# Routed queues padded to 64 rows, each tile worked as two 64-row parts in two column groups of TensorE

## The chip, the cores and the metric

One core of a Trainium2 chip runs the whole program. The metric is the device time of one execution in microseconds; lower is better. TensorE is the matrix engine (PE in the rows, PEld its weight loads), VectorE is DVE, ScalarE is ACT, GpSimd is POOL, and SyncE is SP, which issues most of the DMAs.

## What is computed

The input is 2048 tokens of width 256, all in float32. Two layers follow each other. Cut to what matters here, each layer's mixture of experts is:

```python
# layer 0: 6 experts, top 2, gelu, biases;  layer 1: 14 experts, top 2, silu, a weight per expert on the normalised input
h  = act(xn @ W1[e] + b1[e])        # 256 -> 512
eo = h @ W2[e] + b2[e]              # 512 -> 256
out = sum over the token's two experts of w[e] * eo
```

Besides that there are in each layer a conditioning product, a normalisation, and a dense (layer 0) or shared (layer 1) feed-forward over all tokens. In layer 0 there is a rotation by matrix exponentials too. None of these is touched.

## The kernel before

Each token is sent to two experts, so a layer has 4096 rows of expert work. `route` finds each token's two experts and `queues` gives each row its place. The rows of one expert stand together in a DRAM tensor `queue[l]`, and each expert's part is padded with zero rows to a multiple of 128, so that a tile of 128 rows belongs to one expert. POOL scatters the rows there with indirect DMAs (`scatter`, L639), and gathers the answers back from `answer[l]` (`gather`, L664). The number of tiles is the most that the padding can need, whatever the tokens are: (4096 + 6·127) // 128 = 37 in layer 0 and (4096 + 14·127) // 128 = 45 in layer 1. All of them are always worked. `table` holds for each tile the position of its expert's weights in `units` (row 0), and a second number (row 1): the position of its biases in layer 0, of its rms weights in layer 1.

The work on a tile runs as a software pipeline (`pipeline`, L120 to L138): step k handles tile k in its first stage, tile k-1 in the next, and so on to lag 4. The first 7 steps and the last 4 are written out and the rest is a hardware loop of two steps with a branch (L135) at its end; for 37 and 45 tiles alike the loop's first step is an odd one. Each engine runs its own `routed(l)` in its own order and waits on semaphores:

- SP loads tile k from the queue (L524) once the transposes of tile k-2 are done, and stores the answer of tile k-4 (L531).
- TensorE, in this order: the first product of tile k-2 (L1476), eight matmuls of 128 weight columns on 128 rows; the two transposes of tile k (L1288); then the read of the address of the expert's weights from `table` (`unit_of`, L1464), and the second product of tile k-3 (L1492), four matmuls of 128 weight columns (the hidden rows) on 256 columns, with the expert's W2 streaming straight from `units`. A float32 matmul leaves two records and two weight loads in the trace, a transpose one.
- DVE in layer 1: reads both numbers of tile k-1 (L1151, L1156) with `value_load`, scales the expert's W1 by the rms weights into `q_w1` (two operations, L1159), copies the transposes of tile k into `q_col` (L1173), waits for the second product (semaphore `o`), copies it to `q_out` (L1184). DVE in layer 0: one read and one copy of W1 (L1154), a read and the bias add on the hidden rows (L1166), a read and the bias add on the answer (L1182).
- ACT: the gelu (L792) or silu (L796), and in layer 0 the copy of the transposes (L801).

All of `q_col`, `q_hidc`, `q_out` and `q_w1` lie in `ring`, 4096 floats on each partition. After the loop ACT's dense work, which writes `ring` as well, waits until the answers are stored.

The first layer's router has a pattern that is used below: its logits (L1332) are made in four column groups of 32 columns each, four matmuls side by side that write four quarters of the partitions.

Of the kernel before, what the change touches and what calls it, by code (L numbers as in the profile page):

```python
# [18 lines left out]
F32 = mybir.dt.float32  # L19
I32 = mybir.dt.int32  # L20
U32 = mybir.dt.uint32
ALU = mybir.AluOpType
# [21 lines left out]
RWIDE = (NT * 7, NT * 14)  # L44
# [11 lines left out]

def routed_tiles(n_experts):

    return (TOPK * T + n_experts * (P - 1)) // P


TILES = tuple(routed_tiles(e) for e in EXPERTS)
# [110 lines left out]
def two_layers(nc, x_rows, x_cols, cond, lora, rows, cols, units0, units1, eb1, eb2, gens, gens_t,  # L173
               w1c, mask1c, consts, identity2, out):
    ctx = ExitStack()
    with ctx:
# [6 lines left out]

        queue = [nc.dram_tensor(f"queue{l}", (TILES[l] * P, D), F32, kind="Internal").ap() for l in range(2)]
        answer = [nc.dram_tensor(f"answer{l}", (TILES[l] * P, D), F32, kind="Internal").ap() for l in range(2)]
# [82 lines left out]
        at = 0  # L268
        q_row = z_all[:, NT - 2:NT, :]
        v, at = cut(at, 2 * D)  # L270
        q_col = v.rearrange("p (s k t) -> p s k t", s=2, k=KC)
        v, at = cut(at, 2 * HID)
        q_hidc = v.rearrange("p (s c t) -> p s c t", s=2, c=HC)
        v, at = cut(at, 2 * D)
        q_out = v.rearrange("p (s d) -> p s d", s=2)
        v, at = cut(at, 2 * W2_AT)
        q_w1 = v.rearrange("p (s n) -> p s n", s=2)
        assert at <= 4096
# [34 lines left out]
        kron = units[:, 5, 0:P]  # L313
# [9 lines left out]
        picked = sb("picked", [P, NT, TOPK])  # L323
        small_e = sb("small_e", [P, 4, 16])
# [139 lines left out]
        def _(sp):  # L464
# [23 lines left out]
            def zero_queue(l):  # L488
                sp.dma_start(queue[l].rearrange("(n p) d -> p n d", p=P),
                             (zeros, zeros1)[l].unsqueeze(1).broadcast_to([P, TILES[l], D])).then_inc(s_qzero[l], 16)  # L490

# [23 lines left out]
            def routed(l):  # L515
# [17 lines left out]
                pipeline(sp, TILES[l], STORE_LAG, step)  # L533
# [14 lines left out]
            sp.wait_ge(L[0].o, TILES[0])  # L548
            sp.wait_ge(L[0].oc, TILES[0])
# [38 lines left out]
        def _(pool):  # L588
# [64 lines left out]
            def gather(l):  # L653
                y = L[l]
                for s in range(2):
                    pool.wait_ge(y.ostore[s], 16 * ((TILES[l] + 1 - s) // 2))
                if l == 0:
                    pool.wait_ge(y.oc, TILES[0])
# [24 lines left out]
        def _(act):  # L683
# [99 lines left out]
            def routed(l):  # L783
                y = L[l]

                def step(st):
                    if st.has(HID_LAG):
                        s, t = st.slot(HID_LAG), st.tile(HID_LAG)
                        hid = q_hidc[:, s, :, :].rearrange("p c t -> p (c t)")
                        if l == 0:  # L790
                            act.wait_ge(y.hb, t + 1)
                            nc.scalar.activation(hid, hid, ACT.Gelu).then_inc(y.ha, 1)  # L792
                        else:
                            act.wait_ge(y.h, t + 1)
                            after(act, y.o, st, HID_LAG, 2)
                            nc.scalar.activation(hid, ps[2 + s][:, :], ACT.Silu).then_inc(y.ha, 1)  # L796
                    if l == 0 and st.has(0):
                        s, t = st.slot(0), st.tile(0)
                        act.wait_ge(y.qt, t + 1)
                        after(act, y.h, st, 0, 2)  # L800
                        nc.scalar.copy(q_col[:, s, :, :].rearrange("p k t -> p (k t)"), ps[s][:, 0:D]).then_inc(y.qtc, 1)  # L801

                if l == 0:
                    act.wait_ge(s_res, NT)
                pipeline(act, TILES[l], STORE_LAG, step)

            def dense(l, blocks, after_routed, between=None):
                y = L[l]

# [3 lines left out]
                if after_routed:  # L813
                    for s in range(2):
                        act.wait_ge(y.ostore[s], 16 * ((TILES[l] + 1 - s) // 2))
# [40 lines left out]
        def _(dve):  # L856
# [92 lines left out]
            def route(l):  # L949
# [27 lines left out]
                ch.then(V.tensor_copy(picked[:, :, :], top_i[:, :, 0:TOPK]))  # L977
# [8 lines left out]
            def queues(l, begun):  # L986
# [28 lines left out]
                tiles_i, tiles, ends, start = (small_e[:, a, 0:E] for a in range(4))  # L1015
# [625 lines left out]
```

## Time and profile before

| | us |
|---|---|
| device time, median of 3 runs | 710.43 |
| lowest and highest of them | 709.69, 713.95 |
| time of the profiled execution | 712.83 |
| span of its trace | 711.0 |

The span is what the rows show; about 1.8 us of the profiled execution lie outside it. In the rows the first number of a timeline line is the start, the second the duration, both in us.

### The profile page before, as it was taken

Reading aid. Unit: us, or ns where it says so; the run is one execution under the profiler, and the core shown is the slowest. Engines: PE = TensorE matmul, PEld = TensorE weight load, DVE = VectorE, ACT = ScalarE, POOL = GpSimd, SP = SyncE. Lnnn points to the kernel's source line nnn. Section 1 sums busy time; section 2 is a strip of 40 time slices with the busy share of each in tenths; the row PEclk is TensorE's granted clock in tenths of the full one; section 3 lists DMA queues with packets and bytes.
Section 4 is the critical chain, followed back from the end, with each engine's and each line's share of the span. In section 5 each row is a group of like instructions: output and inputs, shape, how many; then the busy total and the mean of one; then the engine's idle time right before and its main releaser. Section 6 shows DMA issues by size and latency. Waiting matters only on the chain.

```text
span 711.0 us, 13039 instructions
## 1 busy us (share of the span) xinstructions
PE 678.9 (95%) x3719; PEld 552.4 (78%) x3720; DVE 329.4 (46%) x891; ACT 168.8 (24%) x379; POOL 177.2 (25%) x239
## 2 busy tenths in 40 slices
PE   7989999899999999999989988979999999999997
PEld 6764798789999995567568846469999999997656
DVE  6776783354444444034177653013444444342063
ACT  0445122222222220311316641201111111111120
POOL 0750673050000004750003314740000000001770
PEclk9999999999999999999999999998999999999999
DMA  9999642632222213895030073231222222221361
GB/s 324 395 376 316 210 148 74 220 115 74 72 68 66 74 59 109 256 378 225 0 119 1 2 295 119 103 104 40 72 74 66 66 74 72 68 66 53 107 181 51
DMA packets 60574, 94.14 MB, mean 132 GB/s; under 512 B 9729, under 2 KB 51585, under 8 KB 57217
## 3 DMA queue, kind: packets, MB, share of 16 engines
q1 hardware_dynamic: 54400, 77.00, 31.4%
q0 software_dynamic: 6144, 16.79, 7.4%
q8 instruction: 15, 0.25, 0.2%
q14 instruction: 15, 0.11, 0.1%
HBM read 59.68 MB, written 34.08 MB: 132 GB/s over the span
## 4 chain that ended last, share of the span: by engine, by line
PE 84%; DVE 5%; POOL 4%; issue 3%; DMA 2%; ACT 1%; DVEq 0%; SPq 0%; ACTq 0%; POOLq 0%
PE ps L1476 21%; PE ps L1492 20%; PE ps L1523 13%; PE ps L1535 12%; PE ps L1288 6%; PE ps L1404 6%; POOL queue L639 4%; PE ps L1353 3%; PE ps L1381 2%; PE ps L1454 1%; DMA z_all<-queue 1%; PE ps L1332 1%; DVE small L1047 1%; DVE ring L922 1%; DVE z_all L890 1%
## 5 line engine op out<-in xcount | busy, mean ns | idle before, releaser
L1476 PEld LDWEIGHTS ps<-ring 128*128 128x128 f32 x1312 | 161.7, 195 | 8.2 <-issue 2.6
L1476 PE MATMUL ps<-ring 128*128 128x128 f32 x1312 | 162.6, 278 | 3.5 <-DVE ring L1159 2.1
L1492 PE MATMUL ps<-units,ring 128*128 x656 | 155.4, 380 | 1.1 <-issue 1.1
L1492 PEld LDWEIGHTS ps<-units,ring 128*128 128x128 f32 x656 | 118.3, 190 | 15.0 <-issue 2.1
L1523 PE MATMUL ps<-znt,units 128*128 (+1 forms) x256 | 113.6, 601 | 2.6 <-DVE units L1135 1.0
L1535 PE MATMUL ps<-units,ring 128*128 128x256 f32 x512 | 112.0, 379 | 3.0 <-issue 3.0
L1535 PEld LDWEIGHTS ps<-units,ring 128*128 128x128 f32 x512 | 97.1, 190 | 20.3 <-issue 7.4
L664 POOL DMA_INDIRECT z_all<-answer,pos_i x32 | 31.1, 973 | 306.3 <-DMA answer<-ring 297.2
L1523 PEld LDWEIGHTS ps<-znt,units 128*128 128x128 f32 x256 | 48.7, 192 | 62.1 <-issue 61.0
L639 POOL DMA_INDIRECT queue<-z_all,pos_i x64 | 63.4, 990 | 59.4 <-DVE table L1040 40.5
L1159 DVE TENSOR_SCALAR ring<-units,col 128x512 f32 x90 | 39.7, 483 | 66.4 <-PE ps L1476 59.8
L796 ACT ACTIVATE ring<-ps 128x512 f32<-128x512 f32 x45 | 26.9, 597 | 159.3 <-PE ps L1476 159.3
L1288 PE MATMUL ps<-con,z_all 128*128 128x128 f32 x260 | 49.6, 277 | 7.2 <-DVE z_all L890 2.7
L792 ACT ACTIVATE ring<-ring 128x512 f32<-128x512 f32 x37 | 23.3, 630 | 106.9 <-DVE ring L1166 106.9
L1404 PE MATMUL ps<-units 128*128 128x256 f32 x184 | 41.9, 382 | 2.7 <-ACT units L732 1.0
L1288 PEld LDWEIGHTS ps<-con,z_all 128*128 128x128 f32 x260 | 32.3, 142 | 15.0 <-DVE z_all L890 5.0
L1202 DVE TENSOR_TENSOR res<-ps,res 128x256 f32<-128x256 f32 x16 | 6.8, 425 | 78.0 <-PE ps L1535 78.0
L1404 PEld LDWEIGHTS ps<-units 128*128 128x128 f32 x184 | 34.2, 190 | 8.9 <-issue 2.1
L825 ACT ACTIVATE ring<-ps,col 128x512 f32<-128x512 f32 x32 | 21.7, 687 | 67.5 <-PE ps L1523 67.5
L1154 DVE COPY ring<-units 128x1024 f32 x37 | 27.7, 750 | 21.4 <-issue 21.2
L828 ACT ACTIVATE ring<-ps 128x512 f32<-128x512 f32 x32 | 18.9, 597 | 67.2 <-PE ps L1523 67.2
L1182 DVE TENSOR_TENSOR ring<-ps,z_all 128x256 f32<-128x256 f32 x37 | 15.7, 425 | 40.0 <-PE ps L1492 40.0
(159 smaller groups left out, 610.0 us busy)
## 6 DMA issues: line engine op xcount, KB each, us to landing
units<-in_units SPq DMA_DIRECT2D x24, 1024.0 KB, 11.0
z_all<-queue SPq DMA_DIRECT2D x82, 128.0 KB, 2.1
answer<-ring SPq DMA_DIRECT2D x82, 128.0 KB, 1.7
queue<-units SPq DMA_DIRECT2D x1, 5760.0 KB, 26.1
queue<-ring SPq DMA_DIRECT2D x1, 4736.0 KB, 32.0
units<-in_x_cols SPq DMA_DIRECT2D x4, 512.0 KB, 9.2
res<-in_x_rows SPq DMA_DIRECT2D x4, 512.0 KB, 10.1
units<-in_w1c SPq DMA_DIRECT2D x4, 512.0 KB, 5.4
```

The costliest lines, as they stand in the source:

```text
L639: nc.gpsimd.indirect_dma_start(queue[l], bass.IndirectOffsetOnAxis(pos_i[:, k, t:t + 1].bitcast(U32), 0), z_all[:, t, :], None).then_inc(y ...
L664: nc.gpsimd.indirect_dma_start(to, None, answer[l], bass.IndirectOffsetOnAxis(pos_i[:, k, t:t + 1].bitcast(U32), 0)).then_inc(y.gather[t / ...
L792: nc.scalar.activation(hid, hid, ACT.Gelu).then_inc(y.ha, 1)
L796: nc.scalar.activation(hid, ps[2 + s][:, :], ACT.Silu).then_inc(y.ha, 1)
L1154: V.tensor_copy(q_w1[:, s, :], flat[:, bass.ds(at, W2_AT)]).then_inc(y.w1, 1)
L1159: V.tensor_scalar(q_w1[:, s, k * HID:(k + 1) * HID], flat[:, bass.ds(at + k * HID, HID)], rms_flat[:, bass.ds(at_rms + k, 1)], None, ALU.m ...
L1288: return nc.tensor.transpose(to, block, ident)
L1404: i = mm(bank[:, mc * D:(mc + 1) * D], xt[:, k, mc * P:(mc + 1) * P], y[:, k, :], start=(k == 0), stop=(k == KC - 1))
L1476: i = mm(ps[2 + s][:, c * P:(c + 1) * P], q_w1[:, s, k * HID + c * P:k * HID + (c + 1) * P], q_col[:, s, k, :], start=(k == 0), stop=(k == ...
L1492: i = mm(ps[6 + s][:, 0:D], q_hidc[:, s, c, :], flat[:, bass.ds(at + W2_AT + c * D, D)], start=(c == 0), stop=(c == HC - 1))
L1523: m = mm(ps[2 + c % 4][:, :], units[:, u, at:at + P], znt[:, k, bass.ds(i * BLK, BLK)], start=(k == 0), stop=(k == KC - 1))
L1535: m = mm(ps[6 + j % 2][:, 0:D], hid_col[:, c, j * P:(j + 1) * P], units[:, u, at:at + D], start=(c == 0), stop=(c == 2 * HC - 1))
```

## The change

The padding goes to 64 rows. A queue then has at most (4096 + 6·63) // 64 = 69 parts of 64 rows in layer 0 and (4096 + 14·63) // 64 = 77 in layer 1; two parts make a tile of 128 rows, so 35 and 39 tiles are worked (`PAIRS`), 74 where there were 82. The two parts of one tile can belong to two experts, so each needs its own weights:

- First product: for each part (a), each of four 128-column blocks of W1 (c) and each half of the contraction (k), the block is split in two column groups of 64 (j). That is 32 matmuls of 64 weight columns on 64 rows, where there were 8 of 128 on 128.
- Second product: part 0's 64 hidden rows go to column group 0 with its W2, part 1's to column group 1 with its own: 8 matmuls of 64 weight columns on 256 columns, where there were 4 of 128. Part 1's W2 is first copied by ACT to `spare` (and in layer 1's odd slots half of it to `rot`), so that only part 0's address is needed in a register.
- TensorE reads that register at the start of its step, and transposes in even steps alone: tile k-1 and tile k, one after the other, ahead of the first product.
- DVE in layer 1 reads two numbers for each of the two rows of `table` (`pair_of`), does four scalings where there were two, and copies the transposes of tile k-1 in place of tile k. In layer 0 it copies part 0's W1 with one read, and does each bias add in two halves after one `pair_of` each.
- ACT in layer 0 copies part 1's W1 (128x1024) and the transposes of tile k-1, then does the gelu and copies part 1's W2 (128x1024). In layer 1 it copies part 1's W2 behind the silu. Each copy has an address read of its own.
- `q_col`, `q_hidc`, `q_out` move from `ring` to `z_all`, and ACT's wait for the stored answers ahead of the dense work goes. `queues` makes 70 and 78 entries of `table` where it made 37 and 45. Scratch buffers move.

The hunks of the diff below are, in this order: the tile counts, `pair_of`, ScalarE, VectorE in layer 1, TensorE.

```diff
-    return (TOPK * T + n_experts * (P - 1)) // P
-TILES = tuple(routed_tiles(e) for e in EXPERTS)
+    return -(-((TOPK * T + n_experts * (SEG - 1)) // SEG) // SEGS)
+PAIRS = tuple(routed_tiles(e) for e in EXPERTS)
+TILES = tuple(SEGS * n for n in PAIRS)
...
+        def pair_of(eng, row, t, min_val, max_val):
+            _, values = nc.values_load_multi_w_load_instructions(table[0:1, row, bass.ds(t * SEGS, SEGS)], engines=[eng],
+                                                                 min_val=min_val, max_val=max_val)
+            return values
...
+                    if l == 0 and st.has(W1_LAG):
+                        s, t = st.slot(W1_LAG), st.tile(W1_LAG)
+                        at = act.value_load(table[0:1, 0, bass.ds(t * SEGS + 1, 1)], min_val=EXPERT_SLOT[l] * UNIT, max_val=top_at)
+                        after(act, y.h, st, W1_LAG, 2)
+                        nc.scalar.copy(q_w1[:, s, 1, :], flat[:, bass.ds(at, W2_AT)])
+                        act.wait_ge(y.qt, t + 1)
+                        nc.scalar.copy(q_col[:, s, :, :].rearrange("p k t -> p (k t)"), ps[s][:, 0:D]).then_inc(y.qtc, 1)
...
-                            nc.scalar.activation(hid, hid, ACT.Gelu).then_inc(y.ha, 1)
+                            nc.scalar.activation(hid, hid, ACT.Gelu)
...
+                        if l == 0 or s == 0:
+                            nc.scalar.copy(spare[l][:, s * W2_AT:(s + 1) * W2_AT], flat[:, bass.ds(at + W2_AT, W2_AT)]).then_inc(y.ha, 1)
...
-                            for k in range(KC):
-                                V.tensor_scalar(q_w1[:, s, k * HID:(k + 1) * HID], flat[:, bass.ds(at + k * HID, HID)],
-                                                rms_flat[:, bass.ds(at_rms + k, 1)], None, ALU.mult).then_inc(y.w1, 1)
+                            at = pair_of(DVE, 0, t, EXPERT_SLOT[l] * UNIT, top_at)
+                            at_rms = pair_of(DVE, 1, t, EXPERT_SLOT[1] * KC, (EXPERT_SLOT[1] + EXPERTS[1] - 1) * KC)
+                            after(dve, y.h, st, W1_LAG, 2)
+                            for a in range(SEGS):
+                                for k in range(KC):
+                                    i = V.tensor_scalar(q_w1[:, s, a, k * HID:(k + 1) * HID], flat[:, bass.ds(at[a] + k * HID, HID)],
+                                                        rms_flat[:, bass.ds(at_rms[a] + k, 1)], None, ALU.mult)
+                            i.then_inc(y.w1, 1)
...
-                    if l == 1 and st.has(0):
-                        s, t = st.slot(0), st.tile(0)
+                    if l == 1 and st.has(W1_LAG):
+                        s, t = st.slot(W1_LAG), st.tile(W1_LAG)
                         dve.wait_ge(y.qt, t + 1)
-                        after(dve, y.h, st, 0, 2)
                         V.tensor_copy(q_col[:, s, :, :].rearrange("p k t -> p (k t)"), ps[s][:, 0:D]).then_inc(y.qtc, 1)
...
+                def turn_rows(st, lag):
+                    s, t = st.slot(lag), st.tile(lag)
+                    pe.wait_ge(y.qload[s], 16 * (st.turn(lag) + 1))
+                    after(pe, y.qtc, st, lag, 2)
+                    transpose2(ps[s], q_row[:, s, :], y.qt)
...
+                    if st.has(OUT_LAG):
+                        t = st.tile(OUT_LAG)
+                        at = pe.value_load(table[0:1, 0, bass.ds(t * SEGS, 1)], min_val=EXPERT_SLOT[l] * UNIT, max_val=top_at)
+                        w2_at = at + W2_AT
+                    if st.k % 2 == 0:
+                        if st.has(1):
+                            turn_rows(st, 1)
+                        if st.has(0):
+                            turn_rows(st, 0)
...
-                        for c in range(HC):
-                            for k in range(KC):
-                                i = mm(ps[2 + s][:, c * P:(c + 1) * P], q_w1[:, s, k * HID + c * P:k * HID + (c + 1) * P],
-                                       q_col[:, s, k, :], start=(k == 0), stop=(k == KC - 1))
+                        for a in range(SEGS):
+                            of = slice(a * SEG, (a + 1) * SEG)
+                            for c in range(HC):
+                                for k in range(KC):
+                                    for j in range(SEGS):
+                                        at = k * HID + c * P + j * SEG
+                                        i = mm(ps[2 + s][j * SEG:(j + 1) * SEG, c * P + a * SEG:c * P + (a + 1) * SEG],
+                                               q_w1[:, s, a, at:at + SEG], q_col[:, s, k, of], start=(k == 0), stop=(k == KC - 1))
...
-                            i = mm(ps[6 + s][:, 0:D], q_hidc[:, s, c, :], flat[:, bass.ds(at + W2_AT + c * D, D)],
+                            mm(ps[6 + s][0:SEG, 0:D], q_hidc[:, s, c, 0:SEG], flat[:, bass.ds(w2_at + c * D, D)],
+                               start=(c == 0), stop=(c == HC - 1))
+                            i = mm(ps[6 + s][SEG:P, 0:D], q_hidc[:, s, c, SEG:P], second_w2(l, s, c),
                                    start=(c == 0), stop=(c == HC - 1))
```

## Rows read from the trace of the kernel before

**Rows 1.** The page's chain that ended last, shares of the span by line

```profile
PE ps L1476 21%; PE ps L1492 20%; PE ps L1523 13%; PE ps L1535 12%; PE ps L1288 6%; PE ps L1404 6%; POOL queue L639 4%; PE ps L1353 3%; PE ps L1381 2%; PE ps L1454 1%; DMA z_all<-queue 1%; PE ps L1332 1%; DVE small L1047 1%; DVE ring L922 1%; DVE z_all L890 1%
```

**Rows 2.** Timeline, layer 1's routed loop: start, us, engine, line, xcount, [idle before <-releaser]

```profile
590.06 0.42 DVE L1184 COPY ring<-ps 128x256 f32<-128x256 f32 x1 [0.67 <-PE ps L1492]
...
592.32 0.88 DVE L1159 TENSOR_SCALAR ring<-units,col 128x512 f32 x2 [1.84 <-PE ps L1476]
593.12 0.41 DVE L1173 COPY ring<-ps 128x256 f32<-128x256 f32 x1
...
593.59 1.95 PE L1476 MATMUL ps<-ring 128*128 128x128 f32 x16
593.90 0.42 DVE L1184 COPY ring<-ps 128x256 f32<-128x256 f32 x1 [0.36 <-PE ps L1492]
...
595.59 1.89 PE L1492 MATMUL ps<-units,ring 128*128 x8
595.63 0.88 DVE L1159 TENSOR_SCALAR ring<-units,col 128x512 f32 x2 [1.31 <-PE ps L1476]
...
596.43 0.42 DVE L1173 COPY ring<-ps 128x256 f32<-128x256 f32 x1
...
597.32 1.95 PE L1476 MATMUL ps<-ring 128*128 128x128 f32 x16
```

**Rows 3.** Timeline in layer 1, where the router's four column groups stand between transposes

```profile
388.67 0.38 PE L1288 MATMUL ps<-con,z_all 128*128 128x128 f32 x2
...
388.98 0.65 PE L1332 MATMUL ps<-znt,ring 128*32 128x128 f32 x16
...
389.56 0.44 PE L1288 MATMUL ps<-con,z_all 128*128 128x128 f32 x2
```

**Rows 4.** TensorE's queue records in layer 1: the last wait before, the first after, 32 records

```profile
L170 PEldq ALU_OP  x1: 36/36/36, 596.6 to 596.6; - x1
...
L1481 PEldq FUSED_REGOPS  x1: 42/42/42, 596.9 to 596.9; - x1
```

**Rows 5.** Timeline, layer 0's routed loop, DVE with one address read between operations

```profile
185.05 0.43 DVE L1182 TENSOR_TENSOR ring<-ps,z_all 128x256 f32<-128x256 f32 x1 [0.81 <-PE ps L1492]
...
185.90 0.69 DVE L1154 COPY ring<-units 128x1024 f32 x1 [0.42 <-issue]
...
186.82 0.69 DVE L1166 TENSOR_TENSOR ring<-ps,eb_col 128x512 f32<-128x512 f32 x1 [0.22 <-PE ps L1476]
```

**Rows 6.** Line 1151, records in DVE's queue: ns min/median/max, first and last start

```profile
L1151 DVEq FUSED_REGOPS  x116: 57/190/197, 130.1 to 642.8; - x116
L1151 DVEq TENSOR_LOAD <-table x82: 300/307/320, 129.7 to 642.5; - x82
L1151 DVEq SEQ_ASSERT  x82: 23/31/39, 130.3 to 643.0; - x82
```

**Rows 7.** Groups by line and form, ACT: busy us, mean ns

```profile
L796 ACT ACTIVATE ring<-ps 128x512 f32<-128x512 f32 x45 | 26.9, 597 | 159.3 <-PE ps L1476 159.3
```

**Rows 8.** Timeline, layer 1's first two steps with work for TensorE

```profile
476.93 0.94 PE L1288 MATMUL ps<-con,z_all 128*128 128x128 f32 x4 [1.77 <-DMA z_all<-queue]
479.94 3.75 PE L1476 MATMUL ps<-ring 128*128 128x128 f32 x16 [2.08 <-DVE ring L1159]
```

**Rows 9.** Groups by line and form, DVE: the two operations that grow with the table

```profile
L1033 DVE TENSOR_TENSOR units<-con,small_e 128x630 f32<-128x630 f32 x1 | 0.8, 815 | 0.0
...
L1036 DVE TENSOR_REDUCE units<-units 128x45 f32<-128x630 f32 x1 | 0.8, 811 | 0.0
...
L1033 DVE TENSOR_TENSOR units<-con,small_e 128x222 f32<-128x222 f32 x1 | 0.4, 391 | 0.0
```

**Rows 10.** DMA queues of the whole span (page): packets, MB, share of 16 engines

```profile
q8 instruction: 15, 0.25, 0.2%
```

**Rows 11.** DMA queues and issues from 495 to 643 us, inside layer 1's loop

```profile
q14 instruction: 1, 0.01, 0.0%
...
z_all<-queue SPq DMA_DIRECT2D x38, 128.0 KB, 2.1
```

More of the change, by code:

```diff
@@ L21 @@
 U32 = mybir.dt.uint32
+DVE = mybir.EngineType.DVE
 ALU = mybir.AluOpType
@@ L181, in sem @@
             return ctx.enter_context(nc.semaphore(name))
-        queue = [nc.dram_tensor(f"queue{l}", (TILES[l] * P, D), F32, kind="Internal").ap() for l in range(2)]
-        answer = [nc.dram_tensor(f"answer{l}", (TILES[l] * P, D), F32, kind="Internal").ap() for l in range(2)]
+        queue = [nc.dram_tensor(f"queue{l}", (PAIRS[l] * P, D), F32, kind="Internal").ap() for l in range(2)]
+        answer = [nc.dram_tensor(f"answer{l}", (PAIRS[l] * P, D), F32, kind="Internal").ap() for l in range(2)]
         wbot_dram = nc.dram_tensor("wbot", (B, D, D), F32, kind="Internal").ap()
@@ L795, in step @@
                             after(act, y.o, st, HID_LAG, 2)
[L796 to L801 removed]
+                            nc.scalar.activation(hid, ps[2 + s][:, :], ACT.Silu)
+                        if l == 0 or s == 0:
+                            nc.scalar.copy(spare[l][:, s * W2_AT:(s + 1) * W2_AT], flat[:, bass.ds(at + W2_AT, W2_AT)]).then_inc(y.ha, 1)
+                        else:
+                            nc.scalar.copy(spare[l][:, W2_AT:W2_AT + W2_AT // 2], flat[:, bass.ds(at + W2_AT, W2_AT // 2)])
+                            nc.scalar.copy(rot[:, :, :].rearrange("p k c -> p (k c)"),
+                                           flat[:, bass.ds(at + W2_AT + W2_AT // 2, W2_AT // 2)]).then_inc(y.ha, 1)
                 if l == 0:
                     act.wait_ge(s_res, NT)
[L805 removed]
+                pipeline(act, PAIRS[l], STORE_LAG, step)
             def dense(l, blocks, after_routed, between=None):
@@ L1014, in queues @@
                 count = et(cum)[:, :, NT - 1:NT].rearrange("p e a -> p (e a)")
-                tiles_i, tiles, ends, start = (small_e[:, a, 0:E] for a in range(4))
+                tiles_i, tiles, ends, start = (scratch[l][:, a, NT * E:NT * E + E] for a in (0, 1, 4, 5))
                 tiles_i = tiles_i.bitcast(I32)
-                ch.then(V.tensor_scalar(tiles_i, count, float(P - 1), None, ALU.add))
-                ch.then(V.tensor_scalar(tiles_i, tiles_i, 7, None, ALU.logical_shift_right))
+                ch.then(V.tensor_scalar(tiles_i, count, float(SEG - 1), None, ALU.add))
+                ch.then(V.tensor_scalar(tiles_i, tiles_i, SEG.bit_length() - 1, None, ALU.logical_shift_right))
                 ch.then(V.tensor_copy(tiles, tiles_i))
@@ L1176, in step @@
                         if l == 0:
-                            at = dve.value_load(table[0:1, 1, bass.ds(t, 1)], min_val=0, max_val=(EXPERTS[0] - 1) * HC)
+                            at = pair_of(DVE, 1, t, 0, (EXPERTS[0] - 1) * HC)
                         dve.wait_ge(y.o, t + 1)
```

104 lines of the change are left out of this document (51 added, 53 removed).

## Prediction

> **What bounds the kernel now.** I read the chain that ended last first. TensorE's two products of the routed tiles, L1476 and L1492, hold 41% of it [rows 1]. Then the timeline of the routed loop: in layer 1 one first product starts at 593.59 and the next at 597.32, so a step takes 3.73 us [rows 2]. It is TensorE's own work. The first product is 16 records in 1.95, of which the last one's 0.28 is mostly tail, so 0.112 each and 1.79 in a row. The second is 8 records in 1.89, the last 0.38: 0.216 each, 1.73. Two transposes are 0.11 each [rows 3], 0.22. Sum 3.74. The loop costs 37 x 3.73 = 138.0 in layer 0 and 45 x 3.73 = 167.9 in layer 1.
>
> VectorE is close behind in layer 1. It waits for the second product, starts its copy of the answer (L1184) at 590.06, does its address reads, starts the scalings at 592.32, and has the transposes copied at 593.12 + 0.41 = 593.53: 3.47 later. In the step without the loop's branch the same way is 593.90 to 596.85, 2.95 [rows 2]. The queue stands still at the wait for the second product: the reads for the next tile always come after that copy. So a second product of step k-1 releases DVE, DVE's step k releases TensorE's step k+1, and two steps cannot be shorter than DVE's way plus one TensorE step. Now that is 3.47 + 0.05 + 1.79 + 1.73 + 0.26 (tail of the last record, semaphores) = 7.3, against 7.46 that two steps take. The slack is 0.16 per two steps, and the change adds to DVE's side.
>
> **The change part by part.** *Fewer steps:* 8 of 82 go, 2 in layer 0 and 6 in layer 1; at the old price that would be 8 x 3.73 = 29.8 us off.
>
> *First product.* 64 records of 64 columns, two at a time in two column groups. The router's four groups show that such records do run side by side: 16 records of 128 columns take 0.65, less the tail of 0.27 that is 0.38 for three rounds and their starts, about 0.11 a round of four, where L1476's 0.112 buys one [rows 2, 3]. Width 64 is not in the trace. A record's pace follows its columns (0.112 at 128, 0.216 at 256), so a round of two takes 0.056 to 0.06; I take 0.058, and 32 rounds are 1.86. If rounds did not pair it would be 3.7.
>
> *Second product.* 16 records in 8 rounds of 256 columns: 8 x 0.216 = 1.73, as before.
>
> *Turning between shapes.* The router stands between transposes. After the second transpose, whose successor would start at 388.67 + 2 x 0.11 = 388.89, the column groups start at 388.98. The group's last round starts at 388.98 + 0.65 - 0.27 = 389.36; a successor would be due at 389.47, and the transposes come at 389.56 with 0.06 of extra duration ahead of their work [rows 3]. So 0.09 to 0.15 a turn, and I take 0.15. Even steps have two turns (to the transposes, back to the groups), 0.15 per step on average.
>
> *TensorE alone* then needs 1.86 + 1.73 + 0.22 + 0.15 = 3.96. Its queue has to dispatch 160 records for the products where it had 48. 32 of them went out between 596.6 and 596.9 [rows 4], some 10 ns each, so 1.6 us: covered. The address read at the start of the step is covered by the second product queued ahead of it, except in the step behind a branch; I add 0.04: 4.0. Below 3.9 it can't come, since 1.86 + 1.73 + 0.22 + 0.09 are there.
>
> A rule speaks against this part. The Trainium skill (TensorE: Matmul & The Clock Gate, section "Wait — 56ns, not 53.3ns?") says that with decoding in microcode the sequencer spends about 62 ns per MATMUL, which then bounds short ones. By it 80 MATMULs would take 5.0 us of each step. Rows 4 hold 16 of them in 0.3 us, 20 ns each with their loads, and are against it.
>
> *Layer 0.* 35 x 4.0 = 140.0, +2.0. DVE has one single and two double reads; from operation to operation one read costs 0.85 (185.05 to 185.90) and 0.92 [rows 5], so with 0.3 for each second value (below) 3 x 0.85 + 0.6 + 0.26 (half a branch) = 3.4, under 4.0. ACT has two copies of 1024 (each less than two of 0.60, L796), one of 256, the gelu: under 3.5 [rows 7]. Both are cover only as long as those prices hold.
>
> *Layer 1, DVE's way.* Two more scalings at 0.40 each (0.88 for two, less one of 0.48): +0.80 [rows 2]. Two reads become double. What must be repeated for a second value is the test of its bounds and the assertion, 190 + 31 ns with gaps, so 0.3; the read itself (307 ns) can be shared [rows 6]. The bounds are 0 and 0.85, a whole read [rows 5]. I take 0.3, as it is nearest to what the row of the test shows: +0.60. DVE's way across the branch becomes 3.47 + 0.05 + 0.80 + 0.60 = 4.92.
>
> *Layer 1, TensorE's side of it.* The branch of DVE falls ahead of an odd step, which releases an even step of TensorE. There the transposes of tile k wait for the copy of tile k-2, DVE's last act of that way, since both use one PSUM bank. So it is transposes 0.22, turn 0.15, 1.86, 1.73, tail and semaphores 0.26: 4.22. Two steps are 4.92 + 4.22 = 9.14, one is 4.57. Without a branch (7 of 39 steps, written out) it is (4.40 + 4.22) / 2, 4.31, say 4.35. Layer 1: 32 x 4.57 + 7 x 4.35 = 176.7, +8.8.
>
> With second values free it is 8.54 / 2 = 4.27 and 4.05: 165.0, -2.9. At 0.85 each it is 10.24 / 2 = 5.12 and 4.85: 197.8, +29.9.
>
> *Start of layer 1.* TensorE waits 2.08 for the first scalings [rows 8]; they come 0.80 + 0.60 later: +1.4.
>
> *Table.* 630 entries cost 0.815 and 222 cost 0.391, 1.04 ns an entry; 78 x 14 = 1092 add 0.48 in each of two operations, +1.0. The scatter waits for them, and TensorE waits 1.77 for the scatter's result in layer 1, so they are on the path [rows 8, 9]. In layer 0 they hide behind the exponentials.
>
> *The rest at nothing:* the moved buffers, smaller zeroing, ACT's dropped wait (TensorE fills four banks, 7 us, before it needs ACT), the eight loads and stores less, which lie beside the products, and ACT's W2 copies in layer 1 (0.6 + 1.2 of a 4.6 us step). Without that cover a queue load costs 2.1 [rows 11].
>
> *Sum:* 2.0 + 8.8 + 1.4 + 1.0 = 13.2. The span of 711.0 becomes 724.2 and its execution 712.83 becomes 726.0. The median of the runs before is 710.43, 2.4 under that execution, so I forecast 723.6 for the median.
>
> **The rivals.**
>
> *Level.* Second values cost nothing. 2.0 - 2.9 + 0.8 + 1.0 = 0.9: 711.3. For it: the read is one call. Against: each value has its own bounds.
>
> *Faster.* DVE's way does not bind, because its queue runs on past the wait and does its reads beside the second product. Then TensorE alone sets layer 1: 39 x 4.0 = 156.0, -11.9, in all 2.0 - 11.9 + 1.0 = -8.9: 701.5. It decides from the point where DVE's way is under 8.0 - 4.22 = 3.8. Against it: in rows 2 the scalings start 2.26 and 1.73 after the answer's copy, never nearer.
>
> *Two reads for two values.* Layer 1 +29.9, its start +2.5, the table +1.0. Layer 0's DVE needs 5 x 0.85 + 0.26 = 4.5, so 35 x 4.5 = 157.5, +19.5. Together +53: 763.
>
> *Code is fetched again in every pass of the loop.* A pass grows from some 150 instructions of TensorE to some 370. The instruction queues bring blocks (15 of them 0.25 MB, 16 KB each), and in 148 us of the old loop one of them moves one small block and the other none [rows 10, 11]; a pass longer than what is kept would fetch in each. There are (35 - 7) / 2 + (39 - 7) / 2 = 30 passes; at two landings of 2.1 [rows 11] less 1.4 of queued work each costs 2.8, so +84 on the forecast: 808. The Trainium skill (Runtime: NRT & Kernel Launch, section "Instruction fetch mechanics") has such a rule: a taken branch whose target lies outside the two-page window stalls for a fetch, though it gives TensorE 128 KB. No loop in this trace is long enough to show it.
>
> *TensorE is slower than its columns.* Rounds do not pair, or the queue dispatches no faster than records run now. Unpaired products are 3.7 and 3.45, a step 7.5, and 74 x 7.5 - 305.9 = +249: 960. Against it are the router's rounds and rows 4. The Trainium skill's 62 ns per MATMUL, 5.0 and some 1.3 for reads and branch, would make steps of 6.3 and 870.
>
> **How the numbers follow.** The forecast has 0.52, and its own range is 715 to 738 (0.058 a round could be 0.065, which adds 0.22 to each step of layer 0, half of it to layer 1, and 0.2 to 0.45 for a second value moves layer 1 by 6). Level has 0.18, faster 0.08, two reads 0.14, code 0.04, slow TensorE 0.04. The range takes in level and two reads and leaves out faster, code and slow TensorE: 709 to 764. A measurement of this kernel tells about 1%, 7 us, from no change. Faster by more: 0.09, the rival and the low end of level. Within: 0.20, the rest of level and the low end of the forecast. Slower: 0.71.
>
> **What would show it.** Right: in layer 0 steps of 4.0 with TensorE never idle; in layer 1 two steps of about 9.1 with TensorE idle some 0.5 a step, its transposes and first product released by DVE's copy of the transposes; the scalings four in 1.7; the answer's copy to the first scaling 2.3 and 2.9. The first product 1.86 to 2.1 for 64 records. Wrong: steps of layer 1 at 4.0 (DVE not in the way), double reads seen as two records of TENSOR_LOAD, instruction packets in the loops, rounds far from 0.058.

## The result and the profile after

The changed kernel takes 741.4 us (median of 4 runs, 741.35 to 743.95), the kernel before beside it 710.6: a ratio of 1.044, 95% interval 1.040 to 1.047. The forecast was 723.6, slower by 13.2; it is slower by 30.8. The profiled executions differ by 28.6 us in span (739.6 against 711.0).

The page of the changed kernel: its span, the share of each engine, the chain by engine and by line, and one DMA queue.

```profile
span 739.6 us, 21648 instructions
...
PE 675.3 (91%) x7655; PEld 500.6 (68%) x7656; DVE 362.2 (49%) x1009; ACT 267.8 (36%) x498; POOL 177.5 (24%) x239
...
q8 instruction: 23, 0.38, 0.2%
...
PE 67%; DVEq 12%; DVE 9%; issue 7%; DMA 4%; ACT 1%; SPq 1%; POOL 0%; ACTq 0%
PE ps L1582 15%; PE ps L1570 15%; PE ps L1527 10%; DVEq L469 9%; PE ps L1537 8%; PE ps L1437 5%; PE ps L1321 5%; DMA z_all<-queue 3%; PE ps L1386 3%; DVE ring L1187 2%; PE ps L1414 2%; DVE z_all L1214 1%; DVE z_all L1203 1%; PE ps L1487 1%; PE ps L1338 1%
```

In the chain of before, the two products held 41% [rows 1]. Here the first (L1527) and the second (L1537) hold 18%, and DVEq, VectorE's instruction queue, holds 12%, 9% at L469. That is `pair_of`, which reads two addresses into registers.

Layer 1's loop, timeline of VectorE (start, duration, line, and in brackets the idle time and what ended it), a step behind the loop's branch and the next:

```profile
603.37 0.42 DVE L1216 COPY z_all<-ps 128x256 f32<-128x256 f32 x1 [0.78 <-PE ps L1539]
606.47 1.67 DVE L1187 TENSOR_SCALAR ring<-units,col 128x512 f32 x4 [2.68 <-issue]
608.06 0.41 DVE L1203 COPY z_all<-ps 128x256 f32<-128x256 f32 x1
608.40 0.41 DVE L1216 COPY z_all<-ps 128x256 f32<-128x256 f32 x1
```

The same stretch, TensorE's transposes and first products:

```profile
603.15 2.04 PE L1527 MATMUL ps<-z_all,ring 128*64 128x64 f32 x64
...
606.85 0.44 PE L1321 MATMUL ps<-con,z_all 128*128 128x128 f32 x2
608.53 0.44 PE L1321 MATMUL ps<-con,z_all 128*128 128x128 f32 x2 [1.25 <-DVE z_all L1203]
608.90 2.09 PE L1527 MATMUL ps<-z_all,ring 128*64 128x64 f32 x64
```

The copy of the answer starts at 603.37, the first scaling at 606.47 (3.10 later, 2.26 before [rows 2]), the transposes are copied at 608.47, and only then may TensorE go on, 1.25 late. One first product starts 5.75 after the last, the next 3.64. Over the whole loop the starts alternate by 3.64 and 5.73, a mean of 4.69 where 4.57 was forecast. TensorE's longest waits (total us, times, longest):

```profile
PE ps L1321 <- DVE z_all L1203: 24.0, 18, 4.1
PE ps L1321 <- DMA z_all<-queue: 6.0, 16, 0.7
PE ps L1582 <- issue: 5.1, 2, 3.9
```

Layer 0's steps alternate too, by 3.64 and 5.01: a mean of 4.33, where 4.0 was forecast. VectorE's timeline there:

```profile
190.85 0.69 DVE L1180 COPY ring<-units 128x1024 f32 x1 [0.54 <-PE ps L1527]
192.55 0.76 DVE L1197 TENSOR_TENSOR z_all<-ps,eb_col 128x256 f32<-128x256 f32 x2 [1.01 <-PE ps L1539]
194.19 0.86 DVE L1214 TENSOR_TENSOR z_all<-ps,z_all 64x256 f32<-64x256 f32 x2 [0.88 <-issue]
195.21 0.69 DVE L1180 COPY ring<-units 128x1024 f32 x1 [0.16 <-issue]
```

Each of its operations seems to wait, at two places for TensorE. But from 190.85 to 195.21 the queue has no hole of over 0.1. Its records in that stretch, operations that run beside it left out (start, duration, instruction, line):

```
190.872  0.075 FUSED_REGOPS  469
190.982  0.765 TENSOR_LOAD   469
191.781  0.190 FUSED_REGOPS  469
192.005  0.023 SEQ_ASSERT    469
192.062  0.190 FUSED_REGOPS  469
192.286  0.023 SEQ_ASSERT    469
192.359  0.040 ALU_OP        177
192.446  0.059 FUSED_REGOPS  1197
192.578  0.059 FUSED_REGOPS  1197
192.709  0.075 FUSED_REGOPS  469
192.818  0.529 TENSOR_LOAD   469
...
194.460  0.316 TENSOR_LOAD   1178
```

The parts are 1.51 for the first double read, 0.35 for dispatching the two halves at L1197, 1.25 for the second double read, 0.40 for the halves at L1214 and 0.85 for the single read and its copy's dispatch: 4.36. In the next step the first double read's load takes 0.53 and not 0.77, and the loop's branch stands in the queue instead: 4.33. So VectorE's copies of W1 start every 4.33 and 4.36 us all through the loop, while TensorE's products alternate by 3.64 and 5.01. The even pace is that of VectorE's queue. All records of the double read (ns min/median/max):

```profile
L469 DVEq FUSED_REGOPS  x386: 65/190/190, 133.1 to 671.3; - x193
L469 DVEq SEQ_ASSERT  x296: 23/23/33, 133.3 to 671.5; - x148
L469 DVEq TENSOR_LOAD <-table x148: 520/535/779, 132.6 to 670.4; - x148
```

One load for two values, as forecast, but of 535 ns and not the 307 of [rows 6], and two tests and two assertions behind it. The second value so costs 0.23 (535 less 307) + 0.28 (192.062 less 191.781) = 0.51, not 0.3.

TensorE's own part came as forecast. The first product, by line and form (busy us, mean ns):

```profile
L1527 PE MATMUL ps<-z_all,ring 128*64 128x64 f32 x4736 | 153.8, 224 | 1.6 <-DVE z_all L1203 1.6
```

That is 74 x 2.08, tail of 0.22 included: 32 rounds of 58 ns, as in the forecast.

One thing had not been foreseen. In layer 1's first dense block TensorE waits 3.92 for VectorE's work on the queue table, and its next 64 products run at a mean granted clock of 0.82: the lower level of 1.2 GHz until 453.4, the full 2.4 GHz from there. The stretch of waiting and the stretch of the products (columns: length, PE busy, clock, DMA share, GB/s):

```profile
443.00:447.00 4.00, 0.47 (x2) 0.95 0.00 0
447.40:464.40 17.00, 17.00 (x64) 0.82 0.45 155
```

The same 64 products of the kernel before, behind a wait of 2.20:

```profile
432.80:446.80 14.00, 14.00 (x64) 1.00 0.48 170
```

The ledger of the span: +2.0 until layer 0's first product (131.54 to 133.52), +12.6 in layer 0 (141.3 to 153.9, from its first product to the dense product behind the loop), +3.0 between the loops, +1.1 at layer 1's start (4.78 to 5.87), +9.9 in layer 1 (171.8 to 181.7). Sum 28.6.

The clock is in two of these terms, and it nearly cancels. Between the loops the 64 products cost 3.0 more (17.03 against 14.05). But the kernel before had a stretch at the lower level there too, from 414.2 to 417.6, ahead of its work on the queue table, which cost it 1.0, and the larger table cost the changed kernel 1.0 (see below). In layer 1 the kernel before ran its first products at the lower level for longer than the changed one. The first row is the kernel before, the second the changed one:

```profile
479.94:485.90 5.96, 5.96 (x28) 0.50 0.08 22
498.62:501.20 2.58, 2.58 (x49) 0.50 0.18 54
```

At half the clock half of each stretch is lost, 3.0 and 1.3. So the clock makes 3.0 - 1.0 - 1.7 = +0.3 of the 28.6, and without it layer 1's loop grew by 11.6.

### The profile page after: what moved, and what is told of

It is laid out like the page before. It is cut to its first block, busy times and chain, and to the rows that moved or that the text cites. A ratio compares the mean times of both kernels' runs of the same rounds, so it can differ in the third digit from the quotient of the medians.

```text
span 739.6 us, 21648 instructions
## 1 busy us (share of the span) xinstructions
PE 675.3 (91%) x7655; PEld 500.6 (68%) x7656; DVE 362.2 (49%) x1009; ACT 267.8 (36%) x498; POOL 177.5 (24%) x239
## 4 chain that ended last, share of the span: by engine, by line
PE 67%; DVEq 12%; DVE 9%; issue 7%; DMA 4%; ACT 1%; SPq 1%; POOL 0%; ACTq 0%
PE ps L1582 15%; PE ps L1570 15%; PE ps L1527 10%; DVEq L469 9%; PE ps L1537 8%; PE ps L1437 5%; PE ps L1321 5%; DMA z_all<-queue 3%; PE ps L1386 3%; DVE ring L1187 2%; PE ps L1414 2%; DVE z_all L1214 1%; DVE z_all L1203 1%; PE ps L1487 1%; PE ps L1338 1%
## 5 line engine op out<-in xcount | busy, mean ns | idle before, releaser
L1527 PEld LDWEIGHTS ps<-z_all,ring 128*64 128x64 f32 x4736 | 148.4, 139 | 13.9 <-issue 6.2
L1527 PE MATMUL ps<-z_all,ring 128*64 128x64 f32 x4736 | 153.8, 224 | 1.6 <-DVE z_all L1203 1.6
L1537 PE MATMUL ps<-units,z_all 128*64 x592 | 140.9, 381 | 2.0 <-ACT units L826 1.7
L1582 PE MATMUL ps<-units,ring 128*128 128x256 f32 x512 | 114.9, 386 | 5.1 <-issue 5.1
L1582 PEld LDWEIGHTS ps<-units,ring 128*128 128x128 f32 x512 | 99.2, 194 | 23.3 <-issue 9.6
L1187 DVE TENSOR_SCALAR ring<-units,col 128x512 f32 x156 | 65.3, 481 | 75.0 <-issue 65.1
L1537 PEld LDWEIGHTS ps<-units,z_all 128*64 128x64 f32 x592 | 75.3, 137 | 35.1 <-issue 2.9
L1539 PE MATMUL ps<-units,z_all 128*64 128x256 f32 x280 | 67.2, 382 | 0.0
L1539 PE MATMUL ps<-z_all 128*64 128x256 f32 x236 | 57.4, 380 | 0.0
L1214 DVE TENSOR_TENSOR z_all<-ps,z_all 64x256 f32<-64x256 f32 x70 | 29.6, 422 | 32.1 <-PE ps L1539 18.6
L852 ACT ACTIVATE ring<-ps 128x512 f32<-128x512 f32 x32 | 18.8, 598 | 69.9 <-PE ps L1570 69.9
```

What stands on the lines that cost most here:

```text
L1187: i = V.tensor_scalar(q_w1[:, s, a, k * HID:(k + 1) * HID], flat[:, bass.ds(at[a] + k * HID, HID)], rms_flat[:, bass.ds(at_rms[a] + k, 1)] ...
L1214: i = V.tensor_tensor(q_out[of, s, :], ps[6 + s][of, 0:D], eb2_sb[of, bass.ds(at[a] * (D // HC), D)], ALU.add)
L1527: i = mm(ps[2 + s][j * SEG:(j + 1) * SEG, c * P + a * SEG:c * P + (a + 1) * SEG], q_w1[:, s, a, at:at + SEG], q_col[:, s, k, of], start=(k ...
L1537: mm(ps[6 + s][0:SEG, 0:D], q_hidc[:, s, c, 0:SEG], flat[:, bass.ds(w2_at + c * D, D)], start=(c == 0), stop=(c == HC - 1))
L1539: i = mm(ps[6 + s][SEG:P, 0:D], q_hidc[:, s, c, SEG:P], second_w2(l, s, c), start=(c == 0), stop=(c == HC - 1))
L1582: m = mm(ps[6 + j % 2][:, 0:D], hid_col[:, c, j * P:(j + 1) * P], units[:, u, at:at + D], start=(c == 0), stop=(c == 2 * HC - 1))
```

## The experiments

The theory (D in the expectations): TensorE needs 4.0 us a step, and VectorE's instruction queue, busy with reading addresses and testing their bounds, sets layer 0 alone, and layer 1 in a chain of two steps with TensorE. The rivals put the loss on TensorE (rounds that don't pair, the turns, the address read), on the queue loads, or on the clock.

**The tests left out.** VectorE's double reads keep their loads but lose tests and assertions.

```diff
-                min_val=min_val, max_val=max_val)
+                min_val=min_val, max_val=max_val,
+                skip_runtime_bounds_check_because=...)
```

> The changed kernel (741.4) with the bounds tests and assertions of VectorE's double reads left out; the reads themselves stay. Theory D (VectorE's instruction queue sets both layers: it never idles in layer 0, and in layer 1 its way plus one TensorE step make two steps): four tests of about 0.27 go from each step. Layer 0's step goes from 4.34 to TensorE's own 4.0, -12; in layer 1 two steps go from 9.39 to 8.3, -17. About 712. Rival L (in layer 0 the late landing of the queue's rows behind the store of the answer sets the pace by itself): layer 0 stays at 4.3, about 724. Rival T (TensorE's turning between shapes costs more than I took): both layers stay, 735 or more.

Measured: 714.08 (711.71 to 717.46), ratio to the kernel before 1.002 [0.999, 1.005]. The records of the double read (ns min/median/max):

```profile
L469 DVEq TENSOR_LOAD <-table x148: 523/535/731, 132.0 to 643.2; - x148
L469 DVEq FUSED_REGOPS  x90: 65/65/75, 155.0 to 638.4; - x90
```

The 296 tests and their assertions are gone and 27 us with them. Steps: 4.08 in layer 0, 4.20 in layer 1. TensorE has exactly the same work, so the loss was not on it.

**No addresses at all on VectorE.** Its reads are gone; it takes the first expert's weights, scales and biases for every tile.

```diff
-            _, values = nc.values_load_multi_w_load_instructions(...)
-            return values
+            return min_val, min_val
...
-    at = dve.value_load(table[0:1, 0, bass.ds(t * SEGS, 1)], ...)
+    at = EXPERT_SLOT[l] * UNIT
```

> The changed kernel with fixed addresses on VectorE in the routed loops, no reads and no tests there, so W1, the rms weights and the biases of VectorE's part are always those of the first expert. Everything else stays. Theory D: TensorE alone is left, 4.0 a step in layer 0 (3.65 in odd steps, 4.3 in even ones) and in layer 1 the same; 35 x 0.34 + 39 x 0.70 = 39 less, about 702. Rival L: layer 0 stays at 4.3, 714. Rival T: steps of 4.3 in both, 727.

Measured: 703.89, ratio 0.988 [0.981, 0.994]. Steps 4.02 in layer 0 and 3.96 in layer 1, each alternating between 3.64 (no transposes) and 4.28 to 4.39. That is TensorE's price as forecast, 3.96 to 4.0. The chain by engine:

```profile
PE 88%; DVE 4%; DMA 3%; issue 2%; ACT 1%; SPq 0%; POOL 0%; DVEq 0%; ACTq 0%
```

**The two layers apart.** The same, but with addresses fixed in one layer alone: layer 0's biases in the one kernel, layer 1's scalings in the other.

```diff
-    at = pair_of(DVE, 1, t, 0, (EXPERTS[0] - 1) * HC)
+    at = (0, 0)
```

> The changed kernel with the bias addresses of VectorE fixed in layer 0 alone (every tile gets the first expert's biases there, so two double register reads a step are gone; layer 1 is as changed). Theory D (VectorE's queue sets layer 0 by itself): layer 0's two steps fall from 8.67 to what TensorE needs, 8.0, so 35 x 0.33 = 11.6 less: 730 us, layer 1 as it is at 4.69 a step. Rival (something else that grew, the late queue loads or TensorE's own address read, sets layer 0): layer 0 stays at 4.33, within 3 us of 741.

```diff
-    at = pair_of(DVE, 0, t, EXPERT_SLOT[l] * UNIT, top_at)
-    at_rms = pair_of(DVE, 1, t, EXPERT_SLOT[1] * KC, ...)
+    at = (EXPERT_SLOT[l] * UNIT,) * 2
+    at_rms = (EXPERT_SLOT[1] * KC,) * 2
```

> The changed kernel with the four addresses of VectorE's scalings fixed in layer 1 alone (every tile gets the first expert's first-layer weights there; layer 0 is as changed). Theory D: layer 1's two steps fall from 9.39 to about 7.95, 39 x 0.72 = 28 less, its start up to 1 less: 713 us, layer 0 as it is at 4.33. If the two layers' shares did not add up (11.6 + 28 against the 37.5 of both), one of them would hide in the other.

Measured: 732.07 with layer 0 fixed, its steps 4.02 and layer 1's unchanged at 4.70; 712.03 with layer 1 fixed, its steps 3.96 and layer 0's unchanged at 4.33. Against 741.4 that is 9.3 and 29.4, together 38.7; both at once gave 37.5. The layers add up within about 1 us, and neither hides in the other. TensorE's first wait, layer 0 fixed:

```profile
PE ps L1321 <- DVE z_all L1203: 24.3, 18, 4.1
```

Layer 1 fixed:

```profile
PE ps L1321 <- DMA z_all<-queue: 9.9, 16, 1.9
```

The wait for the copy of the transposes is layer 1's alone; with that layer fixed it is gone. The queue loads that end TensorE's waits in layer 0 are late because VectorE's answers are: SyncE issues the load behind the store of the answer (595.14 behind 594.59 in layer 1's timeline, 196.12 behind 195.22 in layer 0's). With layer 0's double reads gone that wait falls from 6.0 us in 16 times to 3.1 in 3.

**One read more in the kernel before**, in layer 1, of a value that nothing uses.

```diff
     at_rms = dve.value_load(table[0:1, 1, bass.ds(t, 1)], ...)
+    dve.value_load(table[0:1, 0, bass.ds(t, 1)], ...)
```

> The kernel before, with one read more (a single value with its test, unused) on VectorE ahead of layer 1's scalings. Theory D: two steps are VectorE's way plus one TensorE step, 7.3 before, against 7.46 that TensorE needs; a read adds 0.85, so 8.15, a step of 4.08 where there was 3.73, over 38 looped steps +13: about 724. Layer 0 stays. Rival (VectorE is in nobody's way as long as its own work is under TensorE's step, 1.7 busy and 2.6 of reads beside it): within 1 of the kernel before.

Measured: 719.61, ratio 1.014 [1.010, 1.018]. Layer 1's steps go from 3.73 to 3.93, layer 0's stay at 3.73. VectorE's timeline:

```profile
561.19 0.42 DVE L1185 COPY ring<-ps 128x256 f32<-128x256 f32 x1 [0.37 <-PE ps L1493]
564.08 0.88 DVE L1160 TENSOR_SCALAR ring<-units,col 128x512 f32 x2 [2.46 <-issue]
...
567.47 0.88 DVE L1160 TENSOR_SCALAR ring<-units,col 128x512 f32 x2 [1.84 <-PE ps L1477]
```

The scalings come 2.89 behind the answer's copy, not 2.26: a single read costs 0.63 there. It shows the two-step chain in the old kernel, with its slack nearly used up. My 4.08 was too high since I had priced a read at 0.85, and since in the step without a branch the scalings still wait for TensorE.

**A control: the kernel before without the tests** on VectorE's reads.

```diff
-    at = dve.value_load(table[0:1, 0, bass.ds(t, 1)], min_val=..., max_val=top_at)
+    at = one_of(DVE, 0, t, min_val=..., max_val=top_at)
```

(`one_of` is the same read with the tests left out; all four reads are changed so.)

> The kernel before with the tests of bounds and their assertions left out on VectorE's address reads, a control: is the time that they cost in the changed kernel also to be had in the old one? By the working of the prediction VectorE's way has a slack of 0.16 in two steps there and TensorE sets both layers at 3.73: within 3 us of the kernel before, steps 3.73. Rival: VectorE binds there too, and the time falls by 5 or more.

Measured: 710.74 against 711.37, ratio 0.999 [0.996, 1.001], steps 3.73 in both layers. What the tests cost in the changed kernel isn't to be had in the old one, where TensorE sets the pace.

**The address read on TensorE, late.** The change reads the second product's address at the start of the step; here it is read between the products again.

```diff
-    if st.has(OUT_LAG):
-        at = pe.value_load(table[0:1, 0, bass.ds(t * SEGS, 1)], ...)
...
+        at = pe.value_load(table[0:1, 0, bass.ds(t * SEGS, 1)], ...)
+        w2_at = at + W2_AT
```

> The changed kernel with TensorE's address read back where it was, between the two products. Theory D: in layer 0 VectorE sets the pace and TensorE has 0.3 a step to spare, so nothing or up to +3. In layer 1 the read (0.9 of the queue, with 0.5 of work ahead of it) makes a bubble of 0.4 to 0.5 in the even step of the two-step chain, +0.25 a step, +8: 742 to 752. Rival: the queue of TensorE runs far enough ahead for the read to be free there as well, 741. Rival: it opens a hole in every step that nothing absorbs, 74 x 0.5 = +37, 778.

Measured: 754.44, ratio 1.058 [1.051, 1.065], 13.0 over the changed kernel and above the 742 to 752 expected: layer 0, which was to absorb the late read, takes 4.46 a step for 4.33, and layer 1 takes 4.93 for 4.69. The wait behind the read:

```profile
PE ps L1533 <- issue: 18.9, 63, 0.6
```

The shorter step goes from 3.64 to 4.11, a hole of 0.47, so the early read is worth 13 us in the changed kernel. The forecast had 0.04 a step for the early read and never priced what the late one would cost.

**Transposes in every step**, so two turns of shape a step, without tests.

```diff
-    if st.k % 2 == 0:
-        if st.has(1):
-            turn_rows(st, 1)
-        if st.has(0):
-            turn_rows(st, 0)
+    if st.has(0):
+        turn_rows(st, 0)
```

> a1_no_tests with the transposes of tile k in every step, not of two tiles in even steps. Two turns between shapes come in each step where there were two in every second one. With 0.15 a turn layer 0, bound by TensorE at 4.0 in a1, goes to 4.15, +5; in layer 1 the chain over VectorE has that turn in it already, 0 to +3. So 5 to 8 above a1_no_tests. If the turns are the cost that I missed (theory T), 15 or more above it.

Measured: 721.33, ratio 1.012 [1.006, 1.019], 7.3 over its base. The shorter step goes from 3.64 to 4.11: 0.47 for one pair of transposes (0.22) and two turns, so 0.125 a turn, inside the 0.09 to 0.15 of the forecast.

**Column groups one after the other**: the first product's loop over the two parts outermost, without tests.

```diff
-    for c in range(HC):
-        for k in range(KC):
-            for j in range(SEGS):
+    for j in range(SEGS):
+        for c in range(HC):
+            for k in range(KC):
```

> a1_no_tests with the two column groups of the first product one after the other (all of group 0's matmuls of a part, then all of group 1's). If the pairing of neighbours is what holds the product at 1.86, its 64 records now take 0.058 each, 3.7: steps of about 5.8 in both layers, +127, about 841. Rival (records run at their dispatch or their weight loads' pace, paired or not): 714.

Measured: 791.06, ratio 1.113 [1.110, 1.117], steps 5.20 in both layers. The product by line and form:

```profile
L1528 PE MATMUL ps<-z_all,ring 128*64 128x64 f32 x4736 | 252.0, 226 | 0.0
```

In the trace the records of one column group by itself start 55 to 59 ns apart, the time that a pair of them took in the alternating order. So the second group rode along at no cost. The mean of 0.053 a record (252.0 us for 4736) is lower, and the expected 5.8 a step was too high, because the last records of one group still run beside the first of the other, and beside the second product.

**TensorE kept busy before the dense block**, without tests: eight products into a free bank ahead of the wait for the queue table.

```diff
+    if between and l == 1:
+        for _ in range(8):
+            mm(ps[0][:, 0:D], con[:, 0:P], con[:, 0:D], start=True, stop=True)
```

> a1_no_tests (714.1) with eight matmuls of no use on TensorE where it waits 3.9 for VectorE's queue table in layer 1's first dense block. In the changed kernel the granted clock is 0.82 in the 17.0 that follow the wait, where the same 64 records take 14.05 in the kernel before, whose wait is 2.2. If the clock is the cause, the 17.0 become 14.0 to 14.2: 3 under a1_no_tests, 711. Rival (the slower product is contention with the scatter's DMAs): no change, 714, and the 64 records stay at 17.

Measured: 712.99 (ratio 1.004 [1.000, 1.007]), against 714.08. The dense products by line and form:

```profile
L1586 PE MATMUL ps<-units,ring 128*128 128x256 f32 x512 | 112.0, 379 | 1.6 <-issue 1.2 <-DVEq L1248 0.4
```

They take 112.0 us. The changed kernel's 512 took 114.9, but those of the version that this one starts from took 113.4: its wait was as long (3.91), its lower level ended sooner, and its 64 products behind the wait took 15.5. So 1.4 us were to be had here and not 3, and 1.1 came in the total, within the spread of the runs. In this version and the two built on it the clock stays up at this place while the DMAs run as before (a share of 0.50 in 439.5 to 453.5, at a granted clock of 1.00), so it was the clock and not the DMAs. What such a wait costs is not fixed, though: behind a wait of 2.9, in the two variants of the kernel before (one read more; no tests), the 64 products took 15.7, and behind a wait of 3.19, in the version with the groups apart, 14.05.

**The copy of the transposes moved to ScalarE** in layer 1, added to the last kernel: VectorE's way ends one operation earlier.

```diff
+    if l == 1 and st.has(W1_LAG):
+        ...
+        nc.scalar.copy(q_col[:, s, :, :]..., ps[s][:, 0:D]).then_inc(y.qtc, 1)
...
-        V.tensor_copy(q_col[:, s, :, :]..., ps[s][:, 0:D]).then_inc(y.qtc, 1)
```

> b2_no_tests_awake with layer 1's copy of the transposes on ScalarE, ahead of its silu, in place of VectorE. Theory D: VectorE's way across the branch goes from about 4.0 to 3.7, and the transposes, which waited for that copy, leave the chain too (0.37 with their turn), so two steps over VectorE are 7.6, under TensorE's 7.9: layer 1 goes from 4.2 to TensorE's 3.96, as with fixed addresses, -9. About 702, faster than the kernel before. If layer 1 stays at 4.2 the copy was not on the way: 711.

Measured: 707.38, ratio 0.995 [0.993, 0.997], 5.6 less than without this edit. Layer 1's steps alternate by 3.64 and 4.28, a mean of 3.96 as with fixed addresses. So the chain from VectorE's copy to TensorE was what tied the two engines. The time missed the 702 expected while the steps met it. In the profiled executions TensorE spent 10.2 us past 400 us at its lower level here, and 3.4 in the version without this edit, which would take back 3.4 of the 9 expected.

**And no test on the single read of layer 0**, added to that.

```diff
-    at = dve.value_load(table[0:1, 0, bass.ds(t * SEGS, 1)], ...)
+    at = one_of(DVE, 0, t * SEGS, ...)
```

> The version with the copy of layer 1 on ScalarE and no tests on the double reads, and now none on the single read of layer 0 either. Theory D: layer 0's two steps go from 8.18 to 8.0 as VectorE's queue gets 0.22 to 0.29 shorter in each, so up to 3 us less than that version's 707: 704 to 706, ratio to before 0.99. Rival (VectorE no longer sets layer 0 at 4.09): within 1 us of 707.

Measured: 704.54, ratio 0.992 [0.989, 0.995], the lowest of the versions that read all their addresses. Layer 0's steps are 4.08, though, where the kernel without this edit has 4.09, so the expectation of 4.0 missed, and the steps don't explain the 2.8 us between the two. The granted clock can: its mean was 0.997 in the four executions at 703.4 to 705.3, and 0.990 and 0.992 in the two at 708.1 and 707.8, where the version without this edit, at 0.990 to 0.996, has its 707.4. That the time fell into the expected 704 to 706 was luck. TensorE's first wait is now

```profile
PE ps L1329 <- DMA z_all<-queue: 8.0, 8, 1.9
```

the queue loads. Whether an earlier load would give the last 0.08 a step wasn't tried.

## Why the prediction was right or wrong, point by point

The direction, and for layer 1 the mechanism, were right; the size was 13.2 where 30.8 came, 28.6 of it in the spans of the two traces. Of the 15.4 between 13.2 and 28.6, 10.6 are layer 0's (12.6 where 2.0 stood), 2.8 layer 1's (11.6 where 8.8 stood), and 2.0 stand ahead of layer 0's first product. The other 2.2 come from the profiled execution of before, which was that much above its median.

*TensorE alone, 3.96 to 4.0 a step: right.* Fixed addresses give 4.02 and 3.96. Its terms hold one by one: 58 ns a round, 0.216 a round of the second product, 0.125 a turn where 0.15 was taken. The rival of rounds that don't pair is refuted by the run with the column groups apart. The Trainium skill (TensorE: Matmul & The Clock Gate, section "Wait — 56ns, not 53.3ns?") gives 62 ns per MATMUL for the case that microcode decodes it. This trace does not show that bound: a step without transposes has 80 records in 3.64 us, 45 ns each with their weight loads, close to the 3.59 that its 32 and 8 rounds add up to.

*Layer 0, "3 x 0.85 + 0.6 + 0.26 (half a branch) = 3.4, under 4.0. Both are cover only as long as those prices hold": this is the step that failed.* They did not hold. The queue needs 4.33 a step in the trace. The reads were put at 3.15 and are 3.35 to 3.6 (0.85, 1.25, and 1.25 or 1.51, the longer one in every second step); and dispatching the four half-width bias additions, 0.35 and 0.40, wasn't in the sum, because I had counted the operations as work of the engine alone. So VectorE's queue, and not TensorE, set the pace. Over 35 steps it makes 12.6 where 2.0 stood. The run with layer 0's double reads gone gives 4.02 back.

*Layer 1's chain of two steps: right as a mechanism, too small.* 8.8 was forecast; 9.9 came, and 11.6 without the clock's share, with steps of 4.69 in the loop where 4.57 was forecast. The nearness of 8.8 and 9.9 owes something to luck. The second value was put at 0.3; from the answer's copy to the first scaling it was 3.10 - 2.26 = 0.84 for two, so 0.42 each. The four scalings took 1.67, as forecast. That neither a level result nor a faster one came, and that fixed addresses give a faster one (703.9 against the 701.5 of that rival), is the same finding from the other side: that rival had TensorE's price right, and its condition, VectorE's way under 3.8, was not met.

*Layer 1's start, +1.4: right (1.1).* *Table, +1.0: right.* The two operations take 1.30 and 1.29 where they took 0.82 and 0.81 [rows 9]:

```profile
L1059 DVE TENSOR_TENSOR units<-con,units 128x1092 f32<-128x1092 f32 x1 | 1.3, 1296 | 0.0
L1062 DVE TENSOR_REDUCE units<-units 128x78 f32<-128x1092 f32 x1 | 1.3, 1290 | 0.0
```

From VectorE's copy of the ranks (424.44 before, 438.04 after) to the product of TensorE that waits for the table (432.78 and 447.38) it is 8.34 and 9.34. The place was another than forecast: TensorE waits for the table ahead of these products, and no longer for the scatter's result.

*Two reads for two values: wrong*, the trace has one load for both. But its 4.5 a step in layer 0 was nearer to the 4.33 than the forecast's cover. *Code fetched again: wrong.* From 515 to 668 us, all of layer 1's loop, the instruction queue (packets, MB, share) moves

```profile
q8 instruction: 2, 0.03, 0.1%
```

and both packets come by 522.8, ahead of the first branch back at 524.9. The other instruction queue moves one small block, at 526.1, as it did before [rows 11]; in layer 0 neither brings one between 160.2 and 279.5. So the passes do not fetch.

*Not foreseen:* the clock, +3.0 behind the wait for the table and +0.3 in all; and the +2.0 ahead of layer 0's first product. That product starts at 130.6 to 131.5 in the three kernels of the old form and at 132.0 to 135.5 in the eleven of the new; why stays open.

## What to carry to other kernels

Where an engine takes its addresses from a table, its instruction queue is a resource of its own: add up the reads, the tests of their bounds and the dispatch of every operation for a step, and compare that with the step, even if the engine is busy half of the time. Splitting a tile multiplies just that sum. And where two engines release each other by turns, look for the longest way through both; moving the last operation of that way to a third engine took layer 1's step from 4.20 to 3.96. When a term of a ledger comes from two single traces, look at the granted clock in both before it is given a cause.

## What the runs showed of the hardware

- The load of a register read of two values took 535 ns on VectorE, that of one value 307 [rows 6]; each value's test and assertion add 0.28. In every second step of layer 0 the double load took about 0.77; the one of the step between, beside the same copy of 128x1024, took 0.53, so the copy alone is not the cause, which stays open.
- Two column groups of 64 columns run at 58 ns for the pair. The records of one group by itself start 55 to 59 ns apart.
- A turn between shapes of the array cost TensorE 0.125.
- Behind a wait of 3.9 us TensorE's clock was granted at 0.82 over the next 17 us in one trace. Behind the same wait in another, 64 products took 15.5 where 14.05 is full clock. Behind waits of 2.9 they took 15.7 in two traces; behind 2.2 and 3.19 the clock stayed at 1.00.
- In layer 0 the view of waits puts VectorE's idle time down to TensorE in places (0.54 "<-PE ps L1527" ahead of 190.85) where its queue was busy with reads: the records of the queue itself have to be read.
